# First tile of a conditioned two-branch kernel reordered: x of tile 1 before the temporal weights, output weights staged in the x buffer, all PSUM banks for the first layers, beta added later

## The edit

In the first tile SyncE loads x of tile 1 behind the first 17 weight slices and ahead of the four temporal ones. The four output slices go into `xraw` once x of tile 1 has been split; ScalarE splits them during the gates, and VectorE after y of tile 1. The first hidden layer and modulation use banks of `psA`, the first soma layer all four banks of `psB`, and the first gate layer does the y products of two banks before their context products. ScalarE writes y of tile 0 from PSUM in place of GpSimd. VectorE turns the first half of the residual after the first channel chunk of the traces, and works the context of tile 1 behind the soma gate. In every tile GpSimd's addition of beta now waits for the low parts of the soma-gate product (`sg_lo`) and no longer for those of the blended traces (`bl_lo`).

```diff
         stage = [res[:, 0], res[:, 1], res[:, 2], res[:, 3], th[:, 0], th[:, 1], normed[:, 0], normed[:, 1]]
+        def staged(i):
+            if i < AT_TEMP:
+                return stage[i % SLOTS], stage_in[i % SLOTS], 16 * (i // SLOTS + 1)
+            if i < AT_OUT:
+                s = (i - AT_TEMP + 1) % KT
+                return stage[s], stage_in[s], 64 if s == 0 else 48
+            return xraw[:, i - AT_OUT], late_in[i - AT_OUT], 16
         block = ctx.enter_context(nc.Block())
...
             load_x0(0)
             sp.wait_ge(ids_in, 16)
-            sid = [sp.value_load(idt[0:1, b:b + 1], min_val=0, max_val=w_subj.shape[0] - 1) for b in range(BATCH)]
-            for i, (src, k, _, _) in enumerate(slices):
+            sid = [sp.value_load(idt[0:1, 0:1], min_val=0, max_val=w_subj.shape[0] - 1)]
+            def load_weight(i):
+                src, k, _, _ = slices[i]
+                rows_k = w_subj[bass.ds(sid[0], 1), k].rearrange("s p e -> p (s e)") if src == "subj" else src[k]
+                buf, landed, _ = staged(i)
+                sp.dma_start(buf, rows_k).then_inc(landed, 16)
+            for k in range(KT):
+                load_weight(k)
+                if k + 1 < KT:
+                    load_x0(k + 1)
+            load_weight(AT_N1)
+            sid.append(sp.value_load(idt[0:1, 1:2], min_val=0, max_val=w_subj.shape[0] - 1))
+            for b in range(BATCH):
+                sp.dma_start(bsubj[:, b], b_subj[bass.ds(sid[b], 1)].rearrange("s p k -> p (s k)"))\
+                  .then_inc(bsubj_in, 16)
+            for i in range(AT_SOMA, AT_TEMP):
                 if i >= SLOTS:
                     sp.wait_ge(w_lo, i - SLOTS + 1)
-                rows_k = w_subj[bass.ds(sid[0], 1), k].rearrange("s p e -> p (s e)") if src == "subj" else src[k]
-                sp.dma_start(stage[i % SLOTS], rows_k).then_inc(stage_in[i % SLOTS], 16)
-                if i + 1 < KT:
-                    load_x0(i + 1)
-                if i == AT_N1:
-                    for b in range(BATCH):
-                        sp.dma_start(bsubj[:, b], b_subj[bass.ds(sid[b], 1)].rearrange("s p k -> p (s k)"))\
-                          .then_inc(bsubj_in, 16)
+                load_weight(i)
+            sp.wait_ge(xl, KT)
+            sp.dma_start(xraw[:], x_t[1]).then_inc(x_in, 16)
+            for i in range(AT_TEMP, AT_OUT):
+                sp.wait_ge(w_lo, AT_TEMP if i == AT_OUT - 1 else i - SLOTS + 1)
+                load_weight(i)
             sp.dma_start(gamma_b[:], gamma.partition_broadcast(P)).then_inc(affine_in, 16)
             sp.dma_start(beta_b[:], beta.partition_broadcast(P)).then_inc(affine_in, 16)
                         sp.dma_start(res[:, i * PAIR:(i + 1) * PAIR, q * P:(q + 1) * P],
                                      turning[q * QP:(q + 1) * QP]).then_inc(res_in, 16)
-            load_x(1)
             spread_mod(0)
+            sp.wait_ge(xl, 2 * KT)
+            for i in range(AT_OUT, END):
+                load_weight(i)
             residual(0)
+            sp.wait_ge(w_lo, END)
             with sp.Fori(0, 2) as n:
                 load_x(n + 2)
                 store(n)
...
                         if k == KT - 1:
                             m.then_inc(l0_mm, 1)
-            def hidden(n):
+            def hidden(n, bank=psB[:, 0]):
                 for k in range(KT):
                     need(pe, y_lo, n * KT + k + 1)
-                    m = split_mm(psB[:, 0], [wn1[:, 0, h, k * P:(k + 1) * P] for h in (HI, LO)], pair(ys, k),
+                    m = split_mm(bank, [wn1[:, 0, h, k * P:(k + 1) * P] for h in (HI, LO)], pair(ys, k),
                                  k == 0, k == KT - 1)
                 m.then_inc(n1_mm, 1)
-            def modulation(n):
+            def modulation(n, bank=psB[:, 2]):
                 need(pe, h1_lo, n + 1)
-                split_mm(psB[:, 2], [wn2[:, h] for h in (HI, LO)], [h1s[:, h] for h in (HI, LO)],
+                split_mm(bank, [wn2[:, h] for h in (HI, LO)], [h1s[:, h] for h in (HI, LO)],
                          True, True).then_inc(mod_mm, 1)
-            def soma_layer(n, first=False):
+            def soma_layer(n):
                 for o in range(KT):
                     if o == 1:
                         need(pe, h1_hi, n + 1)
                     if o >= 2:
                         need(pe, soma_done, n * KT + o - 1)
                     for k in range(KT):
-                        if first and o == 0:
-                            weights(AT_SOMA + k + 1)
                         m = split_mm(psB[:, 1 - o % 2], cols(wsoma, k, o), pair(ys, k), k == 0, k == KT - 1)
                     m.then_inc(s_mm, 1)
-            def gate_layer(n, first=False):
-                for o in range(KT):
+            def first_soma_layer():
+                for o in range(KT):
+                    pe.wait_ge(y0_full, o + 1)
+                    for k in range(KT):
+                        if o == 0:
+                            weights(AT_SOMA + k + 1)
+                        m = split_mm(psB[:, o], cols(wsoma, k, o), pair(ys, k), k == 0, k == KT - 1)
+                    m.then_inc(s_mm, 1)
+                    if o == 1:
+                        pe.wait_ge(n2_done, 1)
+                        modulation(0, psA[:, 2])
+            def gate_of_y(o):
+                for k in range(KT):
+                    split_mm(psA[:, o], cols(wg, k, o), pair(ys, k), k == 0, False)
+            def gate_of_ctx(n, o):
+                for i, k in enumerate(CTX_ORDER):
                     if o == 0:
-                        need(pe, ln_centred, n * KT)
-                    for k in range(KT):
-                        if first and o == 0:
-                            weights(AT_G + k + 1)
-                        split_mm(psA[:, o], cols(wg, k, o), pair(ys, k), k == 0, False)
-                    for i, k in enumerate(CTX_ORDER):
-                        if o == 0:
-                            need(pe, ctx_lo, n * KT + i + 1)
-                            if first:
-                                weights(AT_G + 2 * KT)
-                        m = split_mm(psA[:, o], cols(wg, KT + k, o), pair(cts, k), False, i == KT - 1)
-                    m.then_inc(g_mm, 1)
+                        need(pe, ctx_lo, n * KT + i + 1)
+                    m = split_mm(psA[:, o], cols(wg, KT + k, o), pair(cts, k), False, i == KT - 1)
+                m.then_inc(g_mm, 1)
+            def gate_layer(n):
+                need(pe, ln_centred, n * KT)
+                for o in range(KT):
+                    gate_of_y(o)
+                    gate_of_ctx(n, o)
+            def first_gate_layer():
+                weights(AT_G + KT)
+                gate_of_y(0)
+                gate_of_y(1)
+                weights(AT_G + 2 * KT)
+                gate_of_ctx(0, 0)
+                gate_of_ctx(0, 1)
+                pe.wait_ge(mod_th, 1)
+                gate_of_y(2)
+                gate_of_ctx(0, 2)
+                pe.wait_ge(h1_hi, 1)
+                gate_of_y(3)
+                gate_of_ctx(0, 3)
...
                     m.then_inc(o_mm, 1)
             def step(n, first=False, last=False, boundary=False):
-                gate_layer(n, first)
+                if first:
+                    first_gate_layer()
+                else:
+                    gate_layer(n)
                 if boundary:
                     pe.wait_ge(w1_lo, KT)
                 if not last:
                 pe.matmul(psA[:, 0, 0:P], ident[:], ident[:], start=True, stop=True)
             first_subject_layer()
             weights(AT_N1 + 1)
-            hidden(0)
-            soma_layer(0, first=True)
-            pe.wait_ge(n2_done, 1)
-            modulation(0)
+            hidden(0, psA[:, 3])
+            first_soma_layer()
             step(0, first=True)
             with pe.Fori(1, 3) as n:
                 step(n)
...
                     act.wait_ge(l0_mm, o + 1)
                     act.activation(ys[:, o, HI], psB[:, o], ACT.Identity, bias=bsubj[:, 0, o:o + 1]).then_inc(y_hi, 1)
+            def full_y0():
+                for o in range(KT):
+                    act.wait_ge(y_lo, o + 1)
+                    act.activation(y[:, o], psB[:, o], ACT.Identity, bias=bsubj[:, 0, o:o + 1]).then_inc(y0_full, 1)
             def make_y(n, b):
...
-            def soma_act(n, some=range(KT)):
+                act.activation(mod_row[:], bank[0:D], ACT.Tanh, bias=half_bn2[:], scale=0.5).then_inc(mod_th, 1)
+            def soma_act(n):
                 need(act, sg_raw, n * KT)
-                for o in some:
+                for o in range(KT):
                     need(act, s_mm, n * KT + o + 1)
                     act.activation(soma[:, o], psB[:, 1 - o % 2], ACT.Gelu, bias=vec[:, V_BSOMA + o:V_BSOMA + o + 1])\
                        .then_inc(soma_done, 1)
+            def first_soma_act(o):
+                act.wait_ge(s_mm, o + 1)
```

(108 more changed lines are left out.)

## The program it belongs to

```python
# x (2, 2048, 512); all float32
x = x + x @ W_subj[id].T + b_subj[id]                  # subject layer; call the sum y
ctx   = causal_ema(y, tau_ctx)                         # h_t = alpha * h_(t-1) + y_t
wg    = sigmoid([y, ctx] @ Wg.T + bg)                  # gate layer, 1024 -> 512
gated = y * wg
mod   = 0.5 + sigmoid(gelu(y @ Wn1.T + bn1) @ Wn2.T + bn2)      # hidden, modulation: 2 rows
traces = [causal_ema(gated * mod[..., d], tau_d) for d in (0, 1)]
temporal = sum_d traces[d] * softmax(blend)[d]
gate  = sigmoid(temporal @ Wtemp.T + btemp)            # temporal layer
soma  = gelu(y @ Wsoma.T + bsoma)                      # soma layer
o     = (soma * gate) @ Wout.T                         # output layer
out   = y + layernorm(o) * gamma + beta
```

## The kernel as it stood

| | us |
|---|---|
| time, median of 3 (lowest to highest) | 586.67 (586.21 to 587.69) |
| span of the profiled execution | 583.2 |
| PE busy | 561.4 (96%) |
| DVE busy | 494.3 (85%) |
| ACT busy | 205.9 (35%) |
| POOL busy | 80.9 (14%) |

### One profiled run, no edit

One profiled execution on the slowest core, in us unless ns is written; L12 is line 12 of the kernel. 1 busy time (PEld: TensorE's weight loads), 2 busy tenths in 40 slices (PEclk: granted clock), 3 DMA queues, 4 the chain that ended last, 5 costly groups with the idle time before them and its releaser, 6 DMA issues.

```text
span 583.2 us, 7063 instructions
## 1 busy us (share of the span) xinstructions
PE 561.4 (96%) x2452; PEld 460.4 (79%) x2452; DVE 494.3 (85%) x744; ACT 205.9 (35%) x342; POOL 80.9 (14%) x108
## 2 busy tenths in 40 slices
PE   8989978999999999999999999999999999999975
PEld 7768847888888888888878888888888888888853
DVE  4999999599995999869996899959999599984986
ACT  4763144311633144233452314432263324421130
POOL 0400040100410021200302004010042002120042
PEclk9999998999999999999999999999999999999999
DMA  7473300213002230141102130021300220022101
GB/s 233 165 227 81 108 0 1 110 37 109 0 19 93 45 96 0 72 144 39 71 1 103 43 108 1 0 109 36 108 0 28 93 47 14 0 75 69 38 0 72
DMA packets 29947, 37.82 MB, mean 65 GB/s; under 512 B 3030, under 2 KB 19414, under 8 KB 29030
## 3 DMA queue, kind: packets, MB, share of 16 engines
q1 hardware_dynamic: 29490, 37.53, 21.2%
q10 hardware_dynamic: 436, 0.01, 0.0%
HBM read 20.73 MB, written 8.42 MB: 50 GB/s over the span
## 4 chain that ended last, share of the span: by engine, by line
PE 69%; DVE 23%; ACT 3%; DMA 2%; issue 2%; SPq 1%; POOL 0%; DVEq 0%; ACTq 0%; POOLq 0%
PE psA L281 10%; PE psA L282 10%; PE psA L283 10%; PE psB L282 9%; PE psB L283 9%; PE psB L281 9%; DVE tr L793 5%; PE psA L377 5%; PE psA L378 5%; PE psA L381 4%; DVE tr L660 3%; DVE th L660 2%; DVE ys L663 2%; DVE cts L663 1%; DMA xraw<-in_x_t 1%
## 5 line engine op out<-in xcount | busy, mean ns | idle before, releaser
L625 POOL TENSOR_TENSOR res<-res,beta_b 128x512 f32<-128x512 f32 x32 | 50.6, 1612 | 332.9 <-DVE cts L663 332.9
L793 DVE TENSOR_TENSOR_SCAN tr<-decay,tr_last,tr 128x512 f32<-128x512 f32 x64 | 78.5, 1269 | 0.0
L516 ACT ACTIVATE th<-psA,half_b 128x512 f32<-128x512 f32 x32 | 21.9, 687 | 105.3 <-PE psA L283 105.3
L377 PE MATMUL psA<-wout,xs_sgs 128*128 128x512 f32 x128 | 51.1, 400 | 6.9 <-ACT xs_sgs L536 6.3
L281 PE MATMUL psA<-cts,wtemp 128*128 128x512 f32 x128 | 50.1, 391 | 3.0 <-DVE cts L663 3.0
L281 PE MATMUL psA<-cts,wg 128*128 128x512 f32 x128 | 50.0, 391 | 1.8 <-DVE cts L663 1.6
L508 ACT ACTIVATE cts<-tr 128x512 fp32r<-128x512 f32 x32 | 20.2, 633 | 89.2 <-DVE tr L800 89.0
L378 PE MATMUL psA<-wout,xs_sgs 128*128 128x512 f32 x128 | 50.5, 395 | 0.0
L282 PE MATMUL psA<-cts,wtemp 128*128 128x512 f32 x128 | 49.8, 389 | 0.0
L283 PE MATMUL psA<-cts,wg 128*128 128x512 f32 x128 | 49.8, 389 | 0.0
L282 PE MATMUL psA<-cts,wg 128*128 128x512 f32 x128 | 49.8, 389 | 0.0
(11 more groups left out here) (136 smaller groups left out, 1203.3 us busy)
## 6 DMA issues: line engine op xcount, KB each, us to landing
res<-normed SPq DMA_DIRECT2D x64, 128.0 KB, 2.7
out<-res SPq DMA_DIRECT2D x32, 256.0 KB, 2.0
xraw<-in_x_t SPq DMA_DIRECT2D x7, 1024.0 KB, 4.9
mod<-mod_rows SPq DMA_DIRECT2D x8, 512.0 KB, 3.5
xraw<-in_x_t SPq DMA_DIRECT2D x4, 256.0 KB, 4.8
res<-in_w_subj SPq DMA_DIRECT2D x4, 256.0 KB, 5.3
res<-in_w_g SPq DMA_DIRECT2D x4, 256.0 KB, 3.5
xraw<-in_w_subj SPq DMA_DIRECT2D x1, 1024.0 KB, 5.1
```

What stands on the lines that cost most here:

```text
L377: pe.matmul(psA[:, j], a, wout[:, k, HI], start=k == 0, stop=False)
L516: act.activation(th[:, o % 2], psA[:, o], ACT.Tanh, bias=half_b[:, V_BG + o:V_BG + o + 1], scale=0.5)\
L625: pool.tensor_tensor(res[:, j], res[:, j], beta_b[:], ALU.add).then_inc(res_beta, 1)
L793: dve.tensor_tensor_scan(buf, decay[:, 1 + d:2 + d].to_broadcast([P, N]), buf, tr_last[:, d, c:c + 1], ALU.mult, ALU.add).then_inc(trace, 1)
```

## A guess before measuring

The prediction took VectorE's chain of waits to bound the first tile and TensorE the rest. It kept 8 us for the first tile, 1 for the boundary tile and about nought for the last, and predicted 578.5 us, range 575.5 to 583.

## Timing with the edit

Change in run time: -2.4%.

| | before | after |
|---|---|---|
| time, median of 4 runs on the same chip, us | 587.18 | 572.77 |
| span of the profiled execution, us | 583.2 | 570.1 |
| PE busy | 561.4 (96%) | 557.2 (98%) |
| DVE busy | 494.3 (85%) | 488.0 (86%) |

The ratio of the times is 0.976, with a 95% interval of 0.9743 to 0.9777: 14.4 us less. The range of the forecast ended at 575.5 us, so the time lies outside it, on the fast side.

The account below looks back on a forecast made before the run.

Parts of the forecast that it names:

- The place of the stalls: First tile: VectorE busy 93% and 99% in two stretches where TensorE starts only 36 and 15 matmuls, not 44.
- some 10 us can be had, and no more: First tile: 8 and 29 missing matmuls, 1.8 and 6.6 us, plus about 1 us of clock, limit the gain.
- the 8 us kept below it for the first tile: First tile: VectorE ready near 80 us instead of 89.3, 9 us less, of which 8 was kept.
- since some stall stays: First tile: some stall was expected to remain, so 8 of the 9 us was kept.
- priced the clock at about 1 us: First tile: TensorE's clock, 0.94 and below after idle time, costs about 1 us more.
- The context, put at 3.7 us: First tile: two context scans leave VectorE's chain, 2.4 us, with their low parts and waits, about 1.3 us.
- The low parts of y without GpSimd beside them: First tile: y starts beside the last trace without GpSimd beside it, saving about 4 us.
- VectorE's waits for x of tile 1 and y of tile 0: First tile: the change takes away VectorE's waits for x and for y of tile 0, about 2 us.
- The output splits only move: First tile: the splits of the output weights change place in VectorE's chain, with no gain counted.
- The 1 us for the boundary tile: Tile at the boundary between batch entries: the change may give 1 us.
- About nought: Last tile: faster soma gate, but beta's four additions, 6.4 us, then stand ahead of the inverse deviation; net about nought.
- The counter-case: Beta slows norm and context in every tile, last norm 3 us later, early loads stall: 588 us; slower, chance 0.04.

## Looking back

### Why the prediction was right on the mechanism and too small in size

**Main cause.** The kernel was bound in its first tile by VectorE's chain in front of the first output layer, and the change lets TensorE run there without a gap. A group of matmuls in the output layer of tile 1 comes 11.4 us earlier (161.46 to 150.09 us), out of 13.1 us of the span. The output layer itself starts at 79.1 us instead of 89.3. With VectorE's order of the first tile put back in the changed kernel (and the loads and ScalarE's order that go with it), it took 580.5 us, 0.990 of the time before, where the whole change gives 0.976. With beta's addition moved alone, the kernel before went from 586.9 to 582.6 us, a ratio of 0.9924. These ratios split the gain in three: beta's place 4.5 us, VectorE's order in the first tile (with the loads and ScalarE's order) 8.2, and what lies between the two kernels (y of tile 0 from ScalarE, all PSUM banks, the order of the first gate layer, the modulation of tile 0 ahead of two gate splits) 1.4. They add to 14.1 us. The 1.4 us is not clear of zero, since the two intervals overlap, and how it divides was not tried. Beta's worth is nearly the same from the other side: put back alone in the changed kernel it costs 4.3 us.

**No single move in VectorE's order carries its 8.2 us.** Put back one at a time in the changed kernel, the context ahead of the soma gate cost 1.4 us, x of tile 1 behind the temporal weights 1.4, and the output splits ahead of the traces 1.0. These are small beside the intervals: all three overlap that of the whole change, the third widely. The sum is 3.8. Counted from the first matmul that uses a weight, so that the start of the execution falls out, tile 1 comes 2.0, 1.5 and 0.7 us later in these three, and 9.3 us later with all put back. Two things make up the rest. One is slack: about 1.8 us in front of the output layer, which each single move could use and all together only once. With the context put back, VectorE's soma gate started 4.2 us later and the output layer 2.4; with all put back 9.4 and 7.5. The other is that putting back all holds more than the three. Of its 9.4 us the context has 3.8, two waits ahead of the traces 3.2 (1.9 for x, 1.2 for the modulation's rows), and about 2.2 are ScalarE's pace at y of tile 1: ScalarE makes it only behind the traces again, and no single run had that. The clock adds to it, at 0.90 and 0.93 in two stretches of 10 us, where the three single runs had 1.00 throughout from 60 to 100 us.

**The place of the stalls: right.** The prediction found them in the stretches from 30 to 40 and from 80 to 90 us, and said that TensorE could reach the output layer near 80 us. It did at 79.1.

**The step that failed: the bound "some 10 us can be had, and no more", and the 8 us kept below it for the first tile.** The first tile gave 11.4 us. The prediction let the output layer begin 9 us earlier and took 1 us off, "since some stall stays". It began 10.2 us earlier (89.3 to 79.1 us), and no wait of TensorE stayed ahead of it. The output layer itself then took 1.5 us less, 10.2 us where it had 11.7 (its first matmul to the last with the high part), because the granted clock, 0.94 and 0.89 in the two stretches of before, stayed at 1.00. The prediction had priced the clock at about 1 us, but only in its bound, and not in the 9. About 0.3 us were lost again behind it.

The bound itself was low because it counted missing matmuls in two stretches only, against 44 as a full 10 us. But a matmul's record lasts 389 ns while the next starts after 227, so one that crosses a border is counted in both stretches, and a full stretch shows 45 or 46. Against 46 the two stretches lack 10 and 31 matmuls, 9.3 us, and those from 70 to 80 and 90 to 100 us, left out of the sum, lack 3 and 5 more, 1.8 us. Such a count is rough: from 10 to 110 us the two kernels differ by 53 matmuls, 12.0 us, where the shift of tile 1 says 11.4.

The forecast of 578.5 us is also not what its terms give. 586.67 less 8 for the first tile and 1 for the boundary tile is 577.7; the 0.8 us between has no term.

**The terms of the sum.** VectorE's chain got shorter by 12.1 us, where the prediction's terms add to 9.7. Its soma gate before, then after:

```profile
87.86 1.29 DVE L660 SCALAR_TENSOR_TENSOR th<-th,soma 128x512 f32<-128x512 f32 x2
```

```profile
75.80 1.28 DVE L751 SCALAR_TENSOR_TENSOR th<-th,soma 128x512 f32<-128x512 f32 x2
```

Two terms are right. The context, put at 3.7 us, took 3.8 in that chain (84.1 to 87.9 us). The low parts of y without GpSimd beside them, put at about 4, went from 6.60 to 2.49 us, 4.1; all of it came because the new order has y ready on ScalarE early. With beta moved alone in the old order, ScalarE's pace of 1.16 us a chunk left only 2.4 us of it. The mis-sized term is VectorE's waits for x of tile 1 and y of tile 0, put at about 2: they were worth 3.5. VectorE is through with the context of tile 0 2.65 us earlier (37.83 us, where it was 40.48), and its wait of 0.85 us for x is gone. Another 0.6 us was won between the start of the traces and y. Of the 12.1 us, 10.2 reached TensorE's start, and the rest is the slack. "The output splits only move" is neither refuted nor shown: put back they cost 1.0 us, with overlapping intervals.

**Beta, boundary and last tile.** The 1 us for the boundary tile was 1.6, and it goes and comes with beta's place alone: moved in the old kernel the tile gained 1.6, put back in the changed one it lost them. "About nought" for the last tile holds by 0.2 us, as a balance of two parts. VectorE's two first soma-gate products, slowed by GpSimd before, fell from 3.09 to 1.31 us; in return the norm waits 2 us for GpSimd, which has added beta first:

```profile
548.81 1.31 DVE L751 SCALAR_TENSOR_TENSOR th<-th,soma 128x512 f32<-128x512 f32 x2 [1.85 <-ACT th L613]
...
560.69 0.75 DVE L751 SCALAR_TENSOR_TENSOR res<-normed,rstd,res 128x512 f32<-128x512 f32 x1 [1.98 <-POOL rstd L727]
```

The counter-case, that beta's additions would now slow norm and context in every tile, is true of the context on VectorE, and not of the norm or of the time. The context scans cost 14.2 us more over the run (39.2 to 53.4), while the norm's products stay at 0.75 and 0.74 us each. In the middle of the kernel TensorE is the bound, and is busy for 340.00 of 340 us.

**Span and time.** The times differ by 14.4 us and the spans by 13.1. In every execution on record the time is about 2.0 us more than the span. So the profiled execution of before, whose time isn't on record, took some 585.2 us by estimate, 2.0 below the median of 587.18, and that of after, at 572.07, was 0.7 below its own. By that estimate the 1.3 us between are the spread of the executions, and no part of the change.

### What to carry to other kernels

Where a saturated engine starves in one tile, the price of the stall is the shift of one late event from tile to tile, with the clock's recovery in it, not a count of instructions in two stretches. An operation of one engine that slows another's need not be removed: here it was enough to move it from beside the operations that TensorE waits for to beside those that it doesn't wait for. Undoing single parts of such a change can undervalue them, since each may hide in slack that the others left; put back all that acts on one engine together as well, and list what that run holds beyond the single ones.

### What the runs showed of the hardware

- VectorE's subtractions, soma-gate products and scans with two inputs in SBUF slow down beside GpSimd's addition by about 1 us each. A low part of y took 0.69 us alone and 1.72 on average beside it, and two context scans 2.46 us alone and 4.47 beside it. A copy of two columns (`w2wide`) took 1.26 us beside GpSimd's sum for y of tile 0, and 0.16 in the kernel after, which has no such sum. ScalarE's operations in the same stretches kept their 0.6 us. The Trainium skill (SBUF — State Buffer, "Who interferes with whom") says that a VectorE instruction with two SBUF inputs contends with a GpSimd instruction that reads SBUF. By that rule, the trace agrees.
- Operations of VectorE that read PSUM were not slowed. In the last tile after, statistics and centring run beside GpSimd's additions (554.74 to 559.77 us) in 0.70 and 0.75 us, the same as without them, and GpSimd's four additions take 5.03 us there, against 7.31 beside the scans in the first tile.
- After TensorE had stood idle for about 4 us, its matmuls started every 0.43 us instead of every 0.227, the clock's lower level (1.2 instead of 2.4 GHz), though by very different lengths: 3.2 us after a wait of 4.15 in the kernel before, 5.4 us after one of 3.93 with beta moved alone. With VectorE's order put back, after one of 3.93, it began 1.2 us behind the first matmul and lasted some 3.4 us. After waits of 1.67 and 2.6 us there was no such stretch. The Trainium skill (TensorE: Matmul & The Clock Gate, "Wait — 56ns, not 53.3ns?") gives 426.7 ns for a matmul of 512 columns at the lower level, with which the trace agrees, and 215.7 at the higher. There this trace has 227, and the measurement decides.
